# A four-layer graph network on one core: layer 2's update, its norm and layer 3's products as one written-out stage; zeroing moved beside layer 1's gathers

## The chip, the cores and the metric

One core of a Trainium2 chip. The metric is the device time of one execution in microseconds, as the median of several runs. Everything is float32.

## The reference, cut to what matters

x is 6250 x 128, with 106250 edges sorted by destination. Four layers, each added to x, each on h, the layer-normed x behind a relu:

```
h = relu(layernorm(x)); x += GAT(h)
h = relu(layernorm(x))
a_in  = segment_mean((h @ W_in.T + b_in)[src], dst)
a_out = segment_mean((h @ W_out.T + b_out)[dst], src)
gi = concat(a_in, a_out) @ w_ih.T + b_ih;  gh = h @ w_hh.T + b_hh
r = sigmoid(gi_r + gh_r); z = sigmoid(gi_z + gh_z); n = tanh(gi_n + r * gh_n)
x += (1 - z) * n + z * h
h = relu(layernorm(x))
x += sum over relations of mean(h[src]) @ rel_w[r].T
   + (h @ root_w[t].T + root_b[t]) for the node's type t (4 types, 7 relations)
h = relu(layernorm(x)); x += edge_attention(h, edge_attr)
```

The means of the second layer are linear, so the kernel sums h first and multiplies by W_in and W_out afterwards; a bias counts only for nodes that have edges.

## The kernel before

**Data.** The nodes are 50 blocks of 128 rows. x, h, `acc`, `aux` and `two_sums` (its first half is `aux2`) lie in SBUF for all blocks. Edges are 831 tiles of 128, run through as 880 steps: a step is a tile's part in one block.

**Stages.** `build` (from L1931) calls one method per stage, and each ends in `end_phase` (L160), which clears semaphores and puts a barrier over all engines. In order: `prepare` (L221), `gat_nodes` (L522), `gat_edges` (L871), `gat_output` (L1055), `scatter_out` (L1319), `gather_sum` for the incoming edges (L1114), `mean_in` (L1287), then `node_products` (L599) for W_in and W_out, `gru` (L1452), `norm` (L1549), `relation_nodes` (L1569), then `gather_sum` for the relations, a norm, the attention's products, `att_edges` (L1666) and `output`.

**Order of the work.** No planner: each engine has its own hand-written queue. `flow` (L769) and `steps` (L791) give every part of a stage a lag in blocks or steps, write out the first turns and put the rest in a hardware loop; `hold` is a wait on a semaphore. So an engine meets its operations in a fixed order, and one that waits holds up all behind it.

**What the change touches.** In `prepare`, ScalarE's queue loads x (L284), waits for a zero row (`nought`, L337) and issues 16 transfers (L286 to L289) that zero the eight scatter tables `t_out`; it then waits for x. VectorE works down a chain that ends at L419; two of its waits are for indirect fetches that GpSimd issues (L299, and seven at L303). In `gat_edges`, GpSimd issues 880 gathers (L725), SyncE loads index rows (L743), VectorE and TensorE work on 16-step batches, and ScalarE has two exponentials per batch (L940, L942), which wait for the running maximum. In `gat_output`, SyncE stores h to the table `t_h` in two halves (L1079), each behind a relu of ScalarE (L459), and waits for both to land (L1080). `scatter_out` begins with loads of index rows by SyncE (L743) for VectorE's selections (L752), and GpSimd waits there for the zeroing (L1362). `t_h` is read by the gathers of the incoming sums.

**The four stages.** `node_products` and `gru` copy a block's inputs to a staging tile (L480), transpose them on TensorE (L500), copy them back (L487) and multiply (L635, L1504). In `gru`, one product over K = 3 x 128 gives 512 columns (r, z, n from the inputs, n from h), VectorE adds the bias (L1522), ScalarE makes sigmoid (L1493) and tanh (L1497), VectorE the rest (L1529 to L1546). `norm` works on x as a whole: a reduction (L436), subtraction (L439), squares on ScalarE (L454), again a reduction (L443), a square root (L456) and a scaling (L448). `relation_nodes` multiplies each block of h by 7 x 128 and 4 x 128 columns (L1635), ScalarE copies the relation part out (L1615, two of 448 columns), SyncE stores it (L1601), VectorE adds the bias (L1652) and the four types' parts to x (L1660). Its banks are double, one set per parity of the block.

## Time and profile before

| | us |
|---|---|
| median of 3 runs (7066.94 to 7075.08) | 7072.77 |
| the profiled execution | 7077.4 |
| its span in the trace | 7075.6 |
| TensorE busy (matmuls) | 4652.5 |
| VectorE busy | 4207.4 |
| ScalarE busy | 1509.2 |
| GpSimd busy | 4798.9 |

The trace times every instruction from the start of the span. PE is TensorE, PEld its weight loads, DVE VectorE, ACT ScalarE, POOL GpSimd, SP SyncE; a q behind the name is the engine's queue of transfers. Busy time leaves out issuing transfers and waiting. A float32 product appears as two passes with a weight load each. The granted clock of TensorE is given as a share of 2.4 GHz. No stage overlaps another, since a barrier lies between.

### The profile page before, as it was taken

The page shows a single profiled execution, that of the slowest core. Times are in us where ns is not written, and L with a number is a line of the kernel's source. Part 1 is how long each engine was busy: PE and PEld are TensorE (multiplying, and loading weights), DVE is VectorE, ACT ScalarE, POOL GpSimd, SP SyncE. Part 2 cuts the span into 40 slices and gives each one's busy share as a digit, 9 for nine tenths or more (in the row PEclk, how much of TensorE's full clock was granted, in tenths as well). Part 3 has the DMA queues.
Part 4 walks back from the last instruction along what each step waited for, and adds up shares of the span by engine and source line. Part 5 has one row for each costly group of instructions (what it writes and reads, how often), then busy time and mean ns, then how long its engine had stood idle before and what let it go on. Part 6 is the DMA issues. An engine that isn't in the chain of part 4 may idle for free. (4 is left out here: it accounts for less than half of the span.)

```text
span 7075.6 us, 130400 instructions
## 1 busy us (share of the span) xinstructions
PE 4652.5 (66%) x21390; PEld 4135.5 (58%) x21391; DVE 4207.4 (59%) x12626; ACT 1509.2 (21%) x3781; POOL 4798.9 (68%) x4319
## 2 busy tenths in 40 slices
PE   1577777724554554547777768777777766767675
PEld 1577777624444444437777764367777755666664
DVE  4566666663333333335555555666666667888888
ACT  1100000022222222210000005410000026666664
POOL 0477777648888888877777760057777737777774
PEclk6555555556566666555555559865555558999997
DMA  8344444346666666654444430255655536666775
GB/s 204 90 103 105 105 105 105 80 97 108 109 107 107 109 107 106 107 84 135 136 133 139 137 108 6 92 157 155 157 154 156 156 87 194 196 195 197 201 199 148
DMA packets 773598, 915.30 MB, mean 129 GB/s; under 512 B 120432, under 2 KB 484336, under 8 KB 773408
## 3 DMA queue, kind: packets, MB, share of 16 engines
q1 hardware_dynamic: 482608, 590.99, 27.7%
q0 software_dynamic: 236704, 290.87, 24.2%
q10 hardware_dynamic: 54096, 31.69, 1.9%
q14 instruction: 166, 1.36, 0.1%
q8 instruction: 24, 0.39, 0.0%
HBM read 670.87 MB, written 242.20 MB: 129 GB/s over the span
## 5 line engine op out<-in xcount | busy, mean ns | idle before, releaser
L1359 POOL DMA_INDIRECT t_out<-two_sums,aux x880 | 1374.7, 1562 | 392.0 <-issue 187.8
L697 POOL DMA_INDIRECT aux<-t_rel,aux x831 | 841.6, 1013 | 696.7 <-DVE aux L1213 443.7
L725 POOL DMA_INDIRECT two_sums<-t_gat,two_sums x880 | 872.5, 991 | 470.3 <-DVE two_sums L949 202.4
L1402 PE MATMUL so_pe<-h_norm,aux 128*128 x1760 | 575.9, 430 | 874.1 <-DVE aux L752 874.1
L725 POOL DMA_INDIRECT two_sums<-t_sent,two_sums x880 | 899.8, 1022 | 364.2 <-issue 247.3
L1402 PEld LDWEIGHTS so_pe<-h_norm,aux 128*128 128x128 f32 x1760 | 469.1, 322 | 937.7 <-issue 937.7
L697 POOL DMA_INDIRECT aux<-t_h,aux x831 | 799.9, 963 | 261.6 <-DMA aux<-t_h,aux 138.1
L1188 PE MATMUL in_sum_p<-aux 128*128 x1760 | 688.7, 495 | 285.9 <-POOLq L696 206.2
L1188 PE MATMUL rel_sum_p<-aux 128*128 x1760 | 686.2, 494 | 141.1 <-POOLq L696 112.3
L929 PE MATMUL ge_po<-two_sums,h_norm 128*128 128x136 f32 x1760 | 697.2, 502 | 31.8 <-DVE acc L866 31.6
L1435 DVE SCALAR_TENSOR_TENSOR two_sums<-two_sums,aux 128x128 f32<-128x128 f32 x880 | 239.3, 292 | 763.2 <-DMA t_out<-two_sums,aux 736.6
L1188 PEld LDWEIGHTS in_sum_p<-aux 128*128 128x128 f32 x1760 | 461.7, 323 | 319.4 <-issue 314.9
L913 PEld LDWEIGHTS ge_pe<-target_scores,two_sums 128*128 128x128 f32 x1760 | 485.6, 333 | 179.0 <-issue 179.0
L1203 PEld LDWEIGHTS rel_sum_p<-inverse_counts,two_sums 128*128 128x128 f32 x1760 | 471.1, 328 | 160.3 <-issue 160.1
L1411 PE MATMUL so_pc<-two_sums 128*128 128x136 f32 x1760 | 563.1, 423 | 1.3 <-ACT two_sums L1392 1.3
L1188 PEld LDWEIGHTS rel_sum_p<-aux 128*128 128x128 f32 x1760 | 468.1, 326 | 161.5 <-issue 157.9
L1272 DVE TENSOR_TENSOR acc<-acc,in_sum_p 128x135 f32 x880 | 260.0, 295 | 429.6 <-PE in_sum_p L1194 327.2
L1795 PE MATMUL ae_po<-two_sums 128*128 128x132 f32 x1760 | 407.6, 319 | 146.5 <-DVE acc L866 142.7
L1392 ACT ACTIVATE two_sums<-so_pc 128x136 f32<-128x136 f32 x880 | 247.5, 281 | 1182.0 <-PE so_pc L1411 1173.1
L929 PEld LDWEIGHTS ge_po<-two_sums,h_norm 128*128 128x128 f32 x1760 | 472.8, 329 | 40.4 <-DVE acc L866 38.6
L913 PE MATMUL ge_pe<-target_scores,two_sums 128*128 x1760 | 401.3, 304 | 141.6 <-DVE two_sums L752 114.9
L1194 PEld LDWEIGHTS in_sum_p<-aux 128*128 128x128 f32 x1760 | 481.4, 334 | 0.0
(283 smaller groups left out, 9451.5 us busy)
## 6 DMA issues: line engine op xcount, KB each, us to landing
two_sums<-t_relrow SPq DMA_DIRECT2D x440, 256.0 KB
aux<-t_relrow SPq DMA_DIRECT2D x220, 256.0 KB
aux<-t_srcrow SPq DMA_DIRECT2D x220, 256.0 KB
t_sel<-aux SPq DMA_DIRECT2D x220, 256.0 KB
t_selT<-two_sums SPq DMA_DIRECT2D x220, 256.0 KB
two_sums<-t_selT SPq DMA_DIRECT2D x220, 256.0 KB
two_sums<-in_edge_t SPq DMA_DIRECT2D x880, 64.0 KB
two_sums<-t_sel SPq DMA_DIRECT2D x220, 256.0 KB
```

Source lines behind the costliest of these rows:

```text
L697: nc.gpsimd.indirect_dma_start(rows[:, r % R, :], None, table, bass.IndirectOffsetOnAxis(idx[:, r:r + 1], 0))\
L725: self.nc.gpsimd.indirect_dma_start(rows[:, at.k % R, :], None, table, bass.IndirectOffsetOnAxis(idx[:, at.k:at.k + 1], 0))\
L913: nc.tensor.matmul(psE[j][:, k * H:(k + 1) * H], self.matrix(selT, at.k), self.strg[:, bass.ds(b, 1), :], start=True, stop=True).then_inc( ...
L929: nc.tensor.matmul(psO[at.k % 4][:, 0:D + H], self.matrix(sel, at.k), rows[:, at.k, :], start=True, stop=True).then_inc(q["summed"], 1)
L1188: m = nc.tensor.matmul(o[:, 0:D], self.matrix(sel, at.k), rows[:, bass.ds(t % R, 1), :].rearrange("p o d -> p (o d)"), start=True, stop=True)
L1194: m = nc.tensor.matmul(o[:, D:D + R_], self.matrix(sel, at.k), self.matrix(hot, at.k, 8)[:, 0:R_], start=True, stop=True)
L1203: nc.tensor.matmul(psW[k // B][:, (k % B) * 8:(k % B + 1) * 8], self.matrix(selT, k), self.inv[:, bass.ds(b, 1), :], start=True, stop=True ...
L1272: v.tensor_tensor(a, a, psO[at.k % len(psO)][:, 0:width], ALU.add).then_inc(q["added"], 1)
L1359: nc.gpsimd.indirect_dma_start(self.t_out[r % TABLES], bass.IndirectOffsetOnAxis(idx[:, r:r + 1], 0), sums[:, r, :], None, compute_op=ALU. ...
L1402: nc.tensor.matmul(psE[k // B][:, (k % B) * D:(k % B + 1) * D], self.matrix(selT, k), self.hn[:, bass.ds(b, 1), :], start=True, stop=True) ...
L1411: nc.tensor.matmul(psC[at.k % 4][:, 0:136], self.matrix(same, at.k), vals[:, at.k, :], start=True, stop=True).then_inc(q["joined"], 1)
L1795: nc.tensor.matmul(psO[at.k // 2 % 2][:, j:j + D + H], self.matrix(sel, at.k), z[:, at.k, :], start=True, stop=True).then_inc(q["summed"], 1)
```

## The change

1. `prepare` no longer zeroes the tables. ScalarE issues one of the 16 pieces in `gat_edges`, ahead of the wait of each of the first 16 batches; its first four turns are written out for that.
2. `gat_output` no longer waits for the store of h. GpSimd waits for it at the start of the incoming sums.
3. `middle` replaces `node_products` for layer 2, `gru`, `norm` and `relation_nodes`. At its start W_in and W_out are multiplied by the gates' weights (`joint`), and the biases with them; a product with K = 101 rows of flags (`gate`) brings the biases in for each block. Inputs are transposed without staging copies. VectorE makes each block's statistics with bn_stats and bn_aggr, the square root runs once for ten blocks, and ScalarE norms a block in one operation, 15 rows behind. Then come the transpose of h (16 rows behind), the relation products (18), their copies (19). All rows are written out; a row is one pass through the parts of `rows_of`. The three banks of the relation products and the one of h's transpose are single; the gates' banks are double.

```diff
+        self.blanked = self.nc.alloc_semaphore("nought_made")
+        self.h_stored = self.nc.alloc_semaphore("h_stored")
...
-                act.wait_ge(blanked, 1)
-                for k, a, b in self.pieces_zeroed():
-                    act.dma_start(self.t_out[k].rearrange("(b p) d -> p b d", p=P)[:, a:b, :],
-                                  self.nought[:].rearrange("p (o d) -> p o d", o=1).broadcast_to([P, b - a, 136]))\
-                        .then_inc(self.zeroed, 16)
                 act.wait_ge(x_in, 16)
...
-                v.memset(self.nought[:], 0.0).then_inc(blanked, 1)
+                v.memset(self.nought[:], 0.0).then_inc(self.blanked, 1)
...
+                zeroed = []
                 def weights(at):
                     if at.k % Q == Q - 1:
                         b = self.batch(at, Q)
+                        if isinstance(b, int) and b < len(self.pieces_zeroed()):
+                            self.zero_piece(act, b)
+                            zeroed.append(b)
                         col = bass.ds(b + 1, 1)
                         hold(act, top["low"], b + 3, go)
                         nc.scalar.activation(cc[:, bass.ds(b, 1)], self.low[:, bass.ds(b, 1)], ACT.Exp,
                                              scale=-1.0, bias=self.low[:, col]).then_inc(q["cc"], 1)
                         nc.scalar.activation(rows[:, at.k - Q + 1:at.k + 1, D:D + H], lg[:], ACT.Exp,
                                              bias=self.low[:, col]).then_inc(q["exped"], 1)
-                self.steps(act, [(0, weights)], unit=R)
+                act.wait_ge(self.blanked, 1)
+                self.steps(act, [(0, weights)], unit=R, begin=len(self.pieces_zeroed()) * Q // R)
+                for n in range(len(zeroed), len(self.pieces_zeroed())):
+                    self.zero_piece(act, n)
...
-                    sp.dma_start(table[:, b, :], self.hn[:, b, :]).then_inc(sent, 16)
-                sp.wait_ge(sent, 32)
+                    sp.dma_start(table[:, b, :], self.hn[:, b, :]).then_inc(self.h_stored, 16)
...
+                if kinds:
+                    pool.wait_ge(self.h_stored, 32)
...
+    def zero_piece(self, act, n):
+        k, a, b = self.pieces_zeroed()[n]
+        act.dma_start(self.t_out[k].rearrange("(b p) d -> p b d", p=P)[:, a:b, :],
+                      self.nought[:].rearrange("p (o d) -> p o d", o=1).broadcast_to([P, b - a, 136]))\
+            .then_inc(self.zeroed, 16)
...
-    def gru(self):
...
+    def middle(self):
...
+        half, C, GN = R // 2, 2 * s.nb + 1, 10
+        LAG = GN + 5
...
+                for dst, src in ((wh[:], io["w_hh_t"]), (w[:, 0:R], io["rel_w_t"]), (w[:, R:R + W], io["root_w_t"]),
+                                 (rb[:], self.bcast_row(io["root_b"], W)), (typ[:], io["node_type_t"])):
+                    sp.dma_start(dst, src).then_inc(q["loaded"], 16)
+                for n_ in range(nb):
+                    hold(sp, q["rows_kept"], 2 * n_ + 2)
+                    sp.dma_start(table[n_], rows[n_ % 2][:]).then_inc(sent[n_ % 2], 16)
...
+                pe.wait_ge(q["flags"], 3)
+                nc.tensor.transpose(psH[0:C, 0:P], flags[:], self.ident[:]).then_inc(q["flags_turned"], 1)
+                pe.wait_ge(q["first_loaded"], 16 * 9)
+                for k, m in enumerate((w_in, w_out)):
+                    mm(psR[k][:, 0:N3], m, wi[:, k, :], start=True, stop=True).then_inc(q["joint_ps"], 1)
+                pe.wait_ge(q["made"], 5)
+                pe.wait_ge(q["constant"], 1)
+                mm(psR[2][0:C, 0:N3], b_in[:], wi[:, 0, :], start=True, stop=False)
+                mm(psR[2][0:C, 0:N3], b_out[:], wi[:, 1, :], start=False, stop=False)
+                mm(psR[2][0:C, 0:N3], unit[:], const[0:1, 0:N3], start=False, stop=True)
+                mm(psR[2][0:C, N3:4 * D], unit[:], const[0:1, N3:4 * D], start=True, stop=True).then_inc(q["joint_ps"], 1)
+                def turn(i):
+                    hold(pe, q["turned"], i - 1)
+                    for k, a in enumerate((self.acc[:, i, 0:D], self.aux2[:, i, 0:D], h_of(i))):
+                        m = nc.tensor.transpose(psT[i % 2][:, k * D:(k + 1) * D], a, self.ident[:])
+                    m.then_inc(q["turned_ps"], 1)
+                def product(i):
+                    if i == 0:
+                        pe.wait_ge(q["joint"], 4)
+                        pe.wait_ge(q["loaded"], 16 * 5)
+                    hold(pe, q["asked"], i - 1)
+                    hold(pe, q["turned"], i + 1)
+                    o, a = psG[i % 2], turned[:, i % 2, :]
+                    mm(o[:, 0:4 * D], gate[0:C, i, :], bias[:], start=True, stop=False)
+                    mm(o[:, 0:2 * D], a[:, 2 * D:N3], wh[:, 0:2 * D], start=False, stop=False)
+                    mm(o[:, N3:4 * D], a[:, 2 * D:N3], wh[:, 2 * D:N3], start=False, stop=False)
+                    mm(o[:, 0:N3], a[:, 0:D], joint[:, 0, :], start=False, stop=False)
+                    mm(o[:, 0:N3], a[:, D:2 * D], joint[:, 1, :], start=False, stop=True).then_inc(q["product"], 1)
+                def turn_h(i):
+                    hold(pe, q["normed"], i + 1)
+                    hold(pe, q["h_turned"], i)
+                    nc.tensor.transpose(psH[:, 0:D], h_of(i), self.ident[:]).then_inc(q["h_turned_ps"], 1)
+                def product_h(i):
+                    hold(pe, q["h_turned"], i + 1)
+                    hold(pe, q["rows_kept"], 2 * i)
+                    hold(pe, q["biased"], i)
+                    for k, (a, b) in enumerate(((0, half), (half, R), (R, R + W))):
+                        m = mm(psR[k][:, 0:b - a], h_turned[:, i % 2, :], w[:, a:b], start=True, stop=True)
+                    m.then_inc(q["h_product"], 1)
+                self.rows_of(nb, LAG + 5, [(0, turn), (1, product), (LAG + 1, turn_h), (LAG + 3, product_h)])
...
+                def copy(i):
+                    hold(act, q["product"], i - 1)
+                    hold(act, q["turned_ps"], i + 1)
+                    a.activation(turned[:, i % 2, :], psT[i % 2][:, 0:N3], ACT.Copy).then_inc(q["turned"], 1)
+                def gates(i):
+                    hold(act, q["updated"], i - 1)
+                    hold(act, q["product"], i + 1)
+                    a.activation(rz[:, i % 2, :], psG[i % 2][:, 0:2 * D], ACT.Sigmoid).then_inc(q["gates"], 1)
+                def candidate(i):
+                    hold(act, q["asked"], i + 1)
+                    a.activation(n[:, i % 2, :], t[:, i % 2, :], ACT.Tanh).then_inc(q["candidate"], 1)
+                def root(i):
+                    if last(i):
+                        g_ = group(i)
+                        hold(act, q["variance"], g_ + 1)
+                        a.activation(rstd[:, g_ * GN:i + 1], rstd[:, g_ * GN:i + 1], ACT.Sqrt).then_inc(q["root"], 1)
+                def norm(i):
+                    hold(act, q["scales"], group(i) + 1)
+                    a.activation(h_of(i), x_of(i), ACT.Relu, scale=rstd[:, i:i + 1], bias=shift[:, i:i + 1])\
+                        .then_inc(q["normed"], 1)
+                def copy_h(i):
+                    hold(act, q["h_product"], i - 1)
+                    hold(act, q["h_turned_ps"], i + 1)
+                    a.activation(h_turned[:, i % 2, :], psH[:, 0:D], ACT.Copy).then_inc(q["h_turned"], 1)
+                def keep(i):
+                    hold(act, sent[i % 2], i // 2 * 16)
+                    hold(act, q["h_product"], i + 1)
+                    for k in range(2):
+                        a.activation(rows[i % 2][:, k * half:(k + 1) * half], psR[k][:, 0:half], ACT.Copy)\
+                            .then_inc(q["rows_kept"], 1)
+                self.rows_of(nb, LAG + 5, [(LAG + 4, keep), (LAG + 2, copy_h), (0, copy), (1, gates), (2, candidate),
+                                           (3, root), (LAG, norm)])
...
+                v.tensor_tensor(gate[0:C], flags_turned[:].rearrange("p (o n) -> p o n", o=1).broadcast_to([C, nb, P]),
+                                here[:].rearrange("p (b o) -> p b o", o=1).broadcast_to([C, nb, P]), ALU.mult)\
+                    .then_inc(q["joint"], 1)
...
+                def moment(i):
+                    hold(dve, q["updated"], i + 1)
+                    hold(dve, q["moments"], i - 1)
+                    v.bn_stats(stats[:, i % 2, :], x_of(i)).then_inc(q["stats"], 1)
+                    hold(dve, q["stats"], i + 1)
+                    v.bn_aggr(moments[:, i, :], stats[:, i % 2, :]).then_inc(q["moments"], 1)
+                    if last(i):
+                        own_ = slice(group(i) * GN, i + 1)
+                        hold(dve, q["moments"], i + 1)
+                        v.tensor_scalar(rstd[:, own_], moments[:, own_, 1], EPS_LN, None, ALU.add)\
+                            .then_inc(q["variance"], 1)
+                def scale(i):
+                    if last(i):
+                        own_, k = slice(group(i) * GN, i + 1), group(i) + 1
+                        hold(dve, q["root"], k)
+                        v.reciprocal(rstd[:, own_], rstd[:, own_]).then_inc(q["inverse"], 1)
+                        hold(dve, q["inverse"], k)
+                        v.scalar_tensor_tensor(shift[:, own_], moments[:, own_, 0], -1.0, rstd[:, own_], ALU.mult,
+                                               ALU.mult).then_inc(q["scales"], 1)
...
+                self.rows_of(nb, LAG + 6, [(LAG + 4, root_bias), (2, ask), (3, update), (3, moment), (4, scale),
+                                           (LAG + 5, root_add)])
+    def rows_of(self, count, lag, parts):
+        for i in range(count + lag):
+            for behind, f in parts:
+                if 0 <= i - behind < count:
+                    f(i - behind)
...
-    def relation_nodes(self):
...
-            self.node_products("a", [self.acc, self.aux2],
-                               [(0, io["W_in_t"], [io["b_in"]], self.gin, self.aux, None),
-                                (1, io["W_out_t"], [io["b_out"]], self.gout, self.aux2, None)])
-            self.end_phase()
-            self.gru()
-            self.end_phase()
-            self.norm("norm2")
-            self.end_phase()
-
-            self.relation_nodes()
+            self.middle()
```

## Rows read from the trace of the kernel before

**Rows 1.** The page's first line: the span.

```profile
span 7075.6 us, 130400 instructions
```

**Rows 2.** Busy us by stretch (PE, PEld, DVE, ACT, POOL), PEclk, DMA share, GB/s.

```profile
0.00:113.20 113.20, 12.48 (x31) 6.91 (x32) 33.13 (x83) 0.04 (x2) 10.36 (x17) 0.74 1.17 289
...
238.80:1409.70 1170.90, 874.64 (x3685) 821.10 (x3685) 714.96 (x2092) 33.57 (x111) 872.49 (x880) 0.50 0.42 102
...
4228.00:4277.20 49.20, 42.57 (x300) 38.02 (x300) 31.25 (x104) 38.15 (x152) 0.00 (x0) 0.89 0.03 6
...
4495.10:4651.40 156.30, 135.97 (x350) 60.96 (x350) 101.12 (x254) 67.27 (x200) 0.00 (x0) 0.96 0.39 153
6400.00:6800.00 400.00, 283.03 (x1932) 249.50 (x1933) 343.51 (x893) 267.38 (x455) 307.37 (x304) 0.95 0.70 199
```

**Rows 3.** The timeline of the preparation: start us, us, engine, line [idle before].

```profile
3.00 109.16 ACTq L287 DMA_DIRECT2D t_out<-nought  x16
...
42.47 1.46 DVE L402 TENSOR_SCALAR acc<-acc,h_norm 128x128 f32<-128x128 int32 x7 [5.90 <-DMA acc<-in_tile_rows,h_norm]
...
52.53 1.09 DVE L419 TENSOR_TENSOR mask<-mask,h_norm 128x896 f32<-128x896 f32 x1
```

**Rows 4.** The gathers of layer 1's edges, line L725: ns min/median/max, first and last start.

```profile
L725 POOL DMA_INDIRECT two_sums<-t_gat,two_sums x880: 938/944/1438, 239.8 to 1379.2; - x176
```

**Rows 5.** Waits from 262 to 1400 us: engine and line, releaser, us, times, longest.

```profile
POOL two_sums L725 <- issue: 187.7, 616, 0.3
...
DVE two_sums L713 <- issue: 32.3, 10, 3.3
```

**Rows 6.** DMA issues, KB where known, median us to landing.

```profile
t_out<-two_sums,aux POOLq DMA_INDIRECT x880, 3.4
...
acc<-in_tile_rows,h_norm POOLq DMA_INDIRECT x7, 6.2
```

**Rows 7.** The preparation's seven fetches, line L303: ns min/median/max.

```profile
L303 POOL DMA_INDIRECT acc<-in_tile_rows,h_norm x7: 942/998/1506, 27.7 to 36.4; - x7
```

**Rows 8.** The timeline from h's relus to the scatter's first selection.

```profile
1479.58 2.87 ACT L459 ACTIVATE h_norm<-h_norm 128x3200 f32<-128x3200 f32 x1 [0.53 <-DVE h_norm L448]
...
1496.40 0.49 DVE L752 TENSOR_SCALAR aux<-aux,partition_index 128x512 f32<-128x512 f32 x1 [3.22 <-DMA aux<-t_relrow]
```

**Rows 9.** The timeline of TensorE, in the gates' stage and in the relations' stage.

```profile
4324.41 0.49 PE L500 MATMUL gru_pt<-ident,acc 128*128 128x128 f32 x3
4324.74 2.74 PE L1504 MATMUL gru_po<-acc 128*128 128x512 f32 x6
...
4559.95 0.27 PE L1627 MATMUL rel_pt<-ident,aux 128*128 128x128 f32 x1
4560.27 2.60 PE L1635 MATMUL rel_po<-aux 128*128 128x448 f32 x6
4562.71 0.27 PE L1627 MATMUL rel_pt<-ident,aux 128*128 128x128 f32 x1
```

**Rows 10.** The timeline of VectorE and ScalarE in the same two stages.

```profile
4328.13 0.28 DVE L1529 TENSOR_TENSOR gru_t<-gru_gates,gru_sums 128x128 f32<-128x128 f32 x1
...
4329.38 0.29 DVE L1546 TENSOR_TENSOR x_res<-x_res,gru_t 128x128 f32 x1
...
4559.43 0.69 DVE L1652 TENSOR_TENSOR root_g<-rel_po,aux 128x512 f32<-128x512 f32 x1 [0.32 <-DVE x_res L1660]
...
4560.04 1.83 DVE L1660 SCALAR_TENSOR_TENSOR x_res<-root_g,own_type,x_res 128x128 f32 x4
...
4562.91 0.98 ACT L1615 ACTIVATE aux<-rel_po 128x448 f32<-128x448 f32 x2 [1.34 <-PE rel_po L1635]
```

**Rows 11.** The timeline: a 6400-element operation, and a table load of ScalarE.

```profile
4220.29 6.83 DVE L1310 TENSOR_TENSOR acc<-acc,aux 128x6400 f32<-128x6400 f32 x1
...
4288.33 1.28 ACT L1493 ACT_TABLE_LOAD   x1
```

**Rows 12.** The timeline of SyncE's queue: the first loads of the gates' stage.

```profile
4280.02 0.80 SPq L1477 DMA_DIRECT2D acc<-in_w_ih_t  x2
```

265 lines of the change are left out of this document (109 added, 156 removed).

## The prediction

> **What bounds the kernel now.** I read the span first [rows 1]: 7075.6 us, and the profiled execution took 7077.4 us. The runs shown have a median of 7072.8 us, 4.6 us less, so a sum made on the trace is carried over by taking 4.6 us off. Then the busy time by stage [rows 2]. Stages are divided by barriers, so they add up, and a stage is worth what ends last in it. Three of them are touched: preparation, the seam between layer 1's output and the scatter, and the four stages from 4228.0 to 4651.4 us. A fourth, layer 1's edges, receives work.
>
> In preparation no engine works after 54 us, yet the next stage starts at 113.2 us. The timeline shows why [rows 3]: ScalarE's queue spends 109.2 us issuing 16 zeroing transfers, while the DMA share is above 1 and the rate 289 GB/s [rows 2]. Each issue waits for the transfer ahead, and the barrier waits for ScalarE.
>
> In layer 1's edges GpSimd is the limit. Its 880 gathers start at 239.8 to 1379.2 us, one per 1.296 us [rows 4], and before nearly each it sat only 0.3 us [rows 5]. ScalarE is busy 33.6 of 1170.9 us.
>
> In the four stages TensorE works at its higher level: clock 0.89 and 0.96 of 2.4 GHz in the first and the last [rows 2].
>
> **Part 1, zeroing leaves preparation.** What then ends last is VectorE's last operation, now at 52.53 + 1.09 = 53.6 us [rows 3]. Its chain gets shorter too: of two waits for indirect fetches, one is shown, 5.90 us [rows 3]; such a fetch lands in 6.2 us here and in 3.4 us for the scatters of a quieter stage [rows 6]. Two times 2.8 is 5.6 us. So the stage ends near 54.2 - 5.6 = 48.6 us with its barrier. I take 63 us saved, bounded by 59 (nothing shortened) and 66. The load of x stays; it stands ahead of the zeroing in the same queue.
>
> **Part 2, the 16 pieces go into layer 1's edges.** ScalarE issues one ahead of each of its first 16 batches. A batch is 16 gathers, 20.7 us; a piece takes 109.2/16 = 6.8 us even under back-pressure, and behind it on ScalarE are only that batch's two exponentials, whose users, VectorE and then TensorE, run 18 and more steps later. So the queue is covered; without that cover each batch would lose up to 6.8 us. The pieces are done by about 600 us, and the scatter waits for them only at 1492 us. The DMA share rises from 0.42 by 0.3 for these batches.
> What could suffer is the gathers. Preparation shows seven fetches under saturated DMA: 27.7 to 36.4 us, 1.45 us apart, median 0.998 us and shortest 0.942 [rows 7], against a median of 0.944 in the edges [rows 4], where the longest is 1.438 as well. The bounds are 0 and 256 x (1.45 - 1.296) = 39 us. The medians differ by 0.05 us and the DMA is saturated for a third of the time (6.8 of 20.7 us): 256 x 0.05 / 3 = 4 us, which I take.
> The Trainium skill (DMA: Bandwidth & Descriptors, "Issuing engines are not separate DMA queues") says transfers issued by any engine share the same 16 DMA engines, which speaks against hiding anything this way. By it alone the price would be up to the whole transfer time; the trace agrees on sharing (the fetch landing above) but shows GpSimd's issuing, not the transfers, as the limit of that stage.
>
> **Part 3, h awaited later.** The last relu ends at 1479.58 + 2.87 = 1482.5 us and releases the second half of the store. VectorE's first selection of the next stage starts at 1496.40 us after 3.22 us of waiting for a load [rows 8], so that stage began by 1493. Without the landing, and with a barrier of some 1.5 us, it begins about 9 us sooner. But the next stage's loads go through the same queue, SP's, behind 3.2 MB of h, so they land about when h does (1492) or 1 us later. I take 4 us; bounds 0 and 9. The later wait is 1.7 ms after the store: nothing.
>
> **Part 4, one stage instead of four.** It replaces 4651.4 - 4228.0 = 423.4 us. The products with W_in and W_out are folded into the gate weights, the biases become one more product, the staging copies go, and the norm runs in groups of ten blocks behind the update. TensorE has left:
> - front of a block: three transposes, 0.33 us (4324.41 to 4324.74 [rows 9]); products of 512 + 256 + 128 + 384 + 384 = 1664 columns. The relation product, 448 + 448 + 512 = 1408 columns, takes 4560.27 to 4562.71 = 2.44 us, so 1664 take 2.88. Sum 3.21 us.
> - back: one transpose, 0.32 us (4559.95 to 4560.27), and 2.44: 2.76 us.
> VectorE: the update runs from L1529 to the end of L1546, 4328.13 to 4329.67 = 1.54 us; the two new statistics operations are in no row: between nothing and 0.46 each (a quarter of L1660's 1.83), I take the upper half, with a wait about 0.7 for both. The back part is 0.61 from L1652's start to L1660's, 1.83, and a wait of 0.3: 2.74 us [rows 10]. Sum 5.0, under TensorE's 5.97 per full row. ScalarE: 0.98 us for the two keeps of 448 columns, and five narrower operations under 0.49 each, so at most 3.4. The square roots bring some ten table loads of 1.28 us [rows 11], which its 2.5 us of slack per row cover.
> So TensorE bounds the rows:
> - start: 14 loads from SP, two of which took 0.80 us to issue [rows 12], and 3.4 us to land: 10 us; VectorE's gate table of 6400 elements takes 6.8 us [rows 11] beside them; then the bias products at half clock and ScalarE's copy: 15.4 us; the first rows at the lower level add 2.5: 18.
> - 17 rows with front only: 17 x 3.21 = 55. 33 full rows: 33 x 5.97 = 197.
> - 17 rows with back only. Here the relation banks are single: keep waits for the product, the next transpose for the copy that stands behind keep on ScalarE. From the start of a product 2.64 us to keep's start (4560.27 to 4562.91 [rows 9, 10]), 0.98 keep, 0.3 for the copy, 0.4 for transpose and weights: 4.3 x 17 = 73.
> - last row: VectorE 0.6 + 2 x 2.1, then the barrier: 6.
> Sum 349, taken as 350: it saves 73 us. The bounds: back rows of 4.0 and no cold rows, 335; stalls of 0.4 us in each row, 375.
>
> **The sum.** 63 - 4 + 4 + 73 = 136 us; 7077.4 - 136 = 6941, and on the runs' median 6937 us.
>
> **Rivals.**
> A. The clock falls in the back-only rows. TensorE then works 2.8 of 4.3 us. For it: layer 1's edges sit at 0.50 with TensorE busy 75%. Against: the attention stage holds 0.95 at 71% [rows 2]. Price: 17 x 2.6 = 44 us more, 6981. The Trainium skill (TensorE: Matmul & The Clock Gate, "Part 4: PE-mode transpose") adds that transposes do not count as activity for the gate; no row here separates them.
> B. The gathers are slowed by the pieces: the bound of part 2, 35 us more than the 4 taken, 6972. If the transfer time simply added, 16 x 6.8 = 109 us, 7042, with no gain left in preparation; against it stands GpSimd as the limit [rows 5].
> C. Written-out code starves an engine: the sequencer must be fed some fifty rows of instructions that no loop repeats. The trace has such stalls where the long loop of layer 1's edges returns: ten of up to 3.3 us on VectorE [rows 5]. Nothing returns in the new stage, which speaks against; ten of them on the engine that bounds would be 33 us, 6970.
> D. Slower than before: the new stage never leaves the lower level of 1.2 GHz, as layer 1's edges do. Then TensorE's 3.21 and 2.76 double: 50 x 3.21 + 50 x 2.76 = 298 us more, 7235. It decides from 136 us lost, that is when nearly half of the stage runs at that level. Against it: the old stages hold means of 0.89 and 0.96 with their starts in them, and with more gaps than the new one.
> E. The change does not do what it says in preparation: something else holds that barrier till 113 us. Then 73 us are left, 7000. Nothing but ScalarE is active after 54 us, so it gets no chance of its own.
>
> **How the numbers follow.** Forecast 0.66, A 0.10, B 0.11 (0.02 of it for the additive case), C 0.08, D 0.02, and 0.03 for a better result than the bounds. The forecast's own range: 16 us of stage bounds, 5 of the seam and 4 of the zeroing below, 25 above: 6910 to 6965. To hold 8 in 10 it reaches up to A, B and C: 6905 to 6985. All but D lie more than 0.2% (14 us, what a measurement of this kernel can tell from no change) under 7073: faster 0.97, same 0.01, slower 0.02.
>
> **What the changed profile would show.** Preparation ends near 49 us with ScalarE's queue empty; the zeroing issues stand between 239 and 600 us and gathers there stay 1.30 us apart; the first selection of the scatter waits some 8 us for its load where it waited 3.2; the new stage lasts 350 us with TensorE over 95% busy in its middle, rows 6 us apart there and 4.3 at the end, clock near 1. It would be wrong if VectorE, not TensorE, is without gaps in the middle (rows over 6.3 us), if the end rows show clock 0.5, or if gathers beside the pieces are over 1.4 us apart.

## The result and the profile after

The median of three runs fell from 7072.77 to 6896.69 us (6893.80 to 6902.26), a ratio of 0.9754 with a 95% interval of 0.9732 to 0.9776. That is 176 us less, where 136 were summed, and 8 us under 6905, the lower end of the range. The profiled execution took 6896.69 us with a span of 6894.9. First the busy time by stage, in the columns of [rows 2]:

```profile
0.00:49.10 49.10, 12.47 (x31) 6.89 (x32) 33.13 (x83) 0.05 (x2) 10.36 (x17) 1.00 0.47 136
...
176.90:1355.20 1178.30, 870.85 (x3685) 818.97 (x3685) 715.38 (x2092) 33.59 (x111) 873.31 (x880) 1.00 0.51 126
1355.20:1429.70 74.50, 1.33 (x4) 0.99 (x4) 65.73 (x36) 18.84 (x9) 0.00 (x0) 0.50 0.06 16
1429.70:3102.50 1672.80, 819.54 (x3520) 756.59 (x3520) 640.39 (x2862) 382.09 (x1320) 1378.62 (x880) 0.63 0.67 107
...
4176.30:4501.70 325.40, 291.04 (x1013) 163.55 (x1013) 205.99 (x683) 140.19 (x368) 0.00 (x0) 0.99 0.20 77
4501.70:5585.10 1083.40, 863.08 (x3520) 783.79 (x3520) 710.11 (x2252) 0.00 (x0) 822.32 (x831) 0.50 0.60 157
5585.10:6894.90 1309.80, 884.75 (x5860) 780.93 (x5860) 1098.85 (x2719) 814.53 (x1426) 887.42 (x880) 0.90 0.65 182
4240.00:4420.00 180.00, 180.00 (x646) 103.98 (x645) 122.38 (x422) 88.26 (x236) 0.00 (x0) 1.00 0.20 80
```

The same view of the kernel before, of the stages that the prediction took as unchanged and of the seam:

```profile
4651.40:5754.40 1103.00, 864.78 (x3520) 785.74 (x3520) 707.43 (x2251) 0.00 (x0) 841.62 (x831) 0.50 0.59 154
5754.40:7075.60 1321.20, 879.01 (x5860) 776.01 (x5860) 1094.97 (x2719) 814.22 (x1426) 899.80 (x880) 0.90 0.64 180
1409.70:1492.80 83.10, 1.34 (x4) 1.00 (x4) 65.71 (x35) 18.84 (x9) 0.00 (x0) 0.50 0.14 40
1492.80:3154.70 1661.90, 823.98 (x3520) 760.02 (x3520) 639.92 (x2862) 382.60 (x1320) 1374.66 (x880) 0.62 0.66 106
```

Stage by stage: preparation 113.2 to 49.1 (64.1 less), layer 1's nodes 2.2 more, edges 1170.9 to 1178.3 (7.4 more), output 8.6 less and scatter 10.9 more, the four stages 423.4 to one of 325.4 (98.0 less). And two stretches that nothing touched are shorter: the relations' sums by 19.6, all behind them by 11.4.

**Preparation.** What ends last is VectorE's operation at 47.02 + 1.09 = 48.1 us, and ScalarE's queue has nothing left to issue. The chain is shorter by its two waits for fetches, as forecast: 5.90 us became 3.01, and 2.59 became nothing. After the stage's last operation comes the next one's first load:

```profile
47.02 1.09 DVE L416 TENSOR_TENSOR mask<-mask,h_norm 128x896 f32<-128x896 f32 x1
49.07 0.36 SPq L540 DMA_DIRECT2D gat<-in_W_proj  x1
```

**The pieces** are issued in 0.4 us each, some 22 us apart, with no sign of the 6.8 us of [rows 3]:

```profile
176.87 0.43 ACTq L1328 DMA_DIRECT2D t_out<-nought  x1
...
202.46 0.38 ACTq L1328 DMA_DIRECT2D t_out<-nought  x1
...
226.39 0.38 ACTq L1328 DMA_DIRECT2D t_out<-nought  x1
```

**The seam.** From the last relu's end to the first scatter it was 1504.25 - 1482.45 = 21.8 us; now it is 1447.98 - 1427.95 = 20.0. The other profiles agree: 21.4 to 22.3 us where the store is awaited, 17.9 to 19.7 where it is not and SyncE stores h. The stage begins sooner, and its first load needs 4.83 us to be issued behind the store of h; VectorE waits 10.33 us where it waited 3.22 [rows 8]:

```profile
1425.08 2.87 ACT L456 ACTIVATE h_norm<-h_norm 128x3200 f32<-128x3200 f32 x1 [0.53 <-DVE h_norm L445]
1427.97 0.77 SPq L1084 DMA_DIRECT2D t_h<-h_norm  x1
1429.63 4.83 SPq L740 DMA_DIRECT2D aux<-t_relrow  x1
...
1440.36 0.49 DVE L749 TENSOR_SCALAR aux<-aux,partition_index 128x512 f32<-128x512 f32 x1 [10.33 <-DMA aux<-t_relrow]
...
1447.98 1.63 POOL L1372 DMA_INDIRECT t_out<-two_sums,aux  x1 [128.90 <-ACT two_sums L1405]
```

**The new stage.** TensorE is busy 180.00 of 180 us in its middle, VectorE 122.38, ScalarE 88.26. A full row of TensorE:

```profile
4301.82 0.27 PE L1574 MATMUL mid_ph<-ident,h_norm 128*128 128x128 f32 x1
4301.93 2.53 PE L1581 MATMUL mid_pr<-aux,two_sums 128*128 128x448 f32 x6
4304.29 0.27 PE L1555 MATMUL mid_pt<-ident,acc 128*128 128x128 f32 x1
...
4304.62 1.02 PE L1565 MATMUL mid_pg<-aux,two_sums 101*128 101x512 f32 x2
...
4306.78 0.81 PE L1569 MATMUL mid_pg<-aux 128*128 128x384 f32 x2
4307.43 0.27 PE L1574 MATMUL mid_ph<-ident,h_norm 128*128 128x128 f32 x1
```

Starts, not durations, are to be read here, since the next product enters before the last has ended. Row to row it is 4307.43 - 4301.82 = 5.61 us: one transpose takes 0.11 (4301.82 to 4301.93), the relation product 2.36, three transposes 0.33, the gates' products 2.81. In the rows with back parts only, TensorE and ScalarE take turns:

```profile
4441.24 0.30 PE L1574 MATMUL mid_ph<-ident,h_norm 128*128 128x128 f32 x1 [1.39 <-ACT two_sums L1622]
4441.38 2.59 PE L1581 MATMUL mid_pr<-aux,two_sums 128*128 128x448 f32 x6
4445.36 0.30 PE L1574 MATMUL mid_ph<-ident,h_norm 128*128 128x128 f32 x1 [1.39 <-ACT two_sums L1622]
```
```profile
4444.07 0.98 ACT L1628 ACTIVATE aux<-mid_pr 128x448 f32<-128x448 f32 x2 [2.59 <-PE mid_pr L1581]
4444.93 0.28 ACT L1622 ACTIVATE two_sums<-mid_ph 128x128 f32<-128x128 f32 x1
```

From the product at 4441.38 it is 2.69 us to the copies, 1.14 to the end of the copy of h's transpose (the two overlap a little), 0.15 to the next transpose and 0.14 from there to the next product: 4.12. The stage then adds up: 13.0 to the first product, 17 front-only rows of 3.13, 33 full rows of 5.605, 17 back-only rows in 69.0, a tail of 5.2. This execution had a good start: the granted clock rose from 0.50 to 1.00 at 4184.6 us, 8 us into the stage. In `after_again` below it rose 13 us into it and the stage took 327.0 us, in `pad_after` 21 us into it and 330.4.

### The profile page after: what moved, and what is told of

Its sections match the earlier page's. It is cut to its first block and busy times, and to the rows that moved or that the text cites. A ratio compares the mean times of both kernels' runs of the same rounds, so it can differ in the third digit from the quotient of the medians.

```text
span 6894.9 us, 127554 instructions
## 1 busy us (share of the span) xinstructions
PE 4604.7 (67%) x21303; PEld 4126.0 (60%) x21304; DVE 4153.1 (60%) x12588; ACT 1449.8 (21%) x3492; POOL 4772.2 (69%) x4319
## 5 line engine op out<-in xcount | busy, mean ns | idle before, releaser
L694 POOL DMA_INDIRECT aux<-t_rel,aux x831 | 822.3, 990 | 598.6 <-DVE aux L1219 345.6
L722 POOL DMA_INDIRECT two_sums<-t_sent,two_sums x880 | 887.4, 1008 | 364.6 <-issue 246.1
L1194 PEld LDWEIGHTS in_sum_p<-aux 128*128 128x128 f32 x1760 | 462.2, 323 | 320.5 <-issue 315.7
L1209 PE MATMUL rel_sum_p<-inverse_counts,two_sums 128*128 x1760 | 416.3, 311 | 118.5 <-DVE two_sums L749 107.6
```

Source lines behind the costliest of these rows:

```text
L694: nc.gpsimd.indirect_dma_start(rows[:, r % R, :], None, table, bass.IndirectOffsetOnAxis(idx[:, r:r + 1], 0))\
L722: self.nc.gpsimd.indirect_dma_start(rows[:, at.k % R, :], None, table, bass.IndirectOffsetOnAxis(idx[:, at.k:at.k + 1], 0))\
L1194: m = nc.tensor.matmul(o[:, 0:D], self.matrix(sel, at.k), rows[:, bass.ds(t % R, 1), :].rearrange("p o d -> p (o d)"), start=True, stop=True)
L1209: nc.tensor.matmul(psW[k // B][:, (k % B) * 8:(k % B + 1) * 8], self.matrix(selT, k), self.inv[:, bass.ds(b, 1), :], start=True, stop=True ...
```

## The experiments

Fifteen kernels ran, four of them (`zero_at_once`, `zero_twice`, `vector_extra`, `h_by_scalar`) on a chip where the kernel before took 7079.64 us in its one run, against 7068 to 7073 on the others. Where a later stage's length could differ by itself, I read marks in the trace: the first start of each series of gathers.

### The three parts alone

`zero_only`, `h_only` and `middle_only` make one numbered part of the change each on the kernel before, with 4, 10 and 4 runs on one chip; `before_again` is the kernel before once more.

> Only the zeroing is moved (parts 1 and 2). Theory (each part keeps to its own stage): preparation 64 us shorter, layer 1's edges some 7 us longer, the rest as before: 7077 - 57 = about 7016 us. Rival (the 11 us that the scatter gained in length and the 20 us that the relation sums lost come with the zeroing): the scatter stage takes 1673 instead of 1662 us, or the relation sums 1083 instead of 1103.

> Only the store of h is awaited later (part 3). Theory: the output stage of layer 1 becomes 8.6 us shorter, and the scatter stage longer by up to the same, since its first loads queue behind the store: 7068 to 7077 us by the trace's count, a gain of 0 to 5 us. Rival (the scatter's 11 us more are not from this part): the scatter stays at 1662 us and the whole gain is 9 us.

> Only the one written-out stage (part 4). Theory (rows are bounded by TensorE's bare passes, 5.6 us, and the start is 5 us shorter than summed): the stage lasts 325 us as in the full change, 98 less, whatever else is there; 6979 us with the later stages as before. Rival 1 (the relation sums and the attention's edges are faster because of this stage: 31 us): 6948. Rival 2 (the stage itself depends on the other parts): it lasts over 335 us.

> The kernel before once more, for its stages. Theory A (the lengths of the sums are fixed by the program): relation sums 1103 us within 2, attention edges within 3, scatter within 3 of the first profile. Theory B (they vary from execution to execution by 10 to 20 us and cancel in the total): one of them is off by more than 8 us.

Measured: before 7068.07 us; zeroing alone 7017.34, ratio 0.9930 (0.9914 to 0.9947); h alone 7065.81, 0.9999 (0.9989 to 1.0008), nothing that can be measured; the new stage alone 6956.02, 0.9843 (0.9827 to 0.9860); `before_again` had a span of 7068.1. The stage alone brings 112 us where its own length fell by 97 (to 326.7), so some of what the untouched stages gained belongs to it. The zeroing brings 51 where preparation gave 64. In its trace the gathers of the edges start at 177.8 to 1318.1 us, 1140.3 us apart, against 1139.4 [rows 4] and 1137.1 to 1141.2 in the other five profiles that zero in the preparation; so the gathers lose 3 us at most. Behind the last of them it is 36.5 us to the stage's end, and 30.4 to 30.6 in those six. `before_again` answers neither theory: its relations' sums are 5 us shorter than before's (table below), more than A's 2 and less than B's 8. So differences of some 5 us in one stage between two single profiles are not read as effects here.

### What bounds the new stage

`no_bias_rows` leaves the product of flags and biases out of every block (and so the gates' biases), and reorders the rest, so that each range of columns is opened by one of them:

```diff
-                    mm(o[:, 0:4 * D], gate[0:C, i, :], bias[:], start=True, stop=False)
```

> The kernel after the change, with the product of flags and biases (K = 101, 512 columns) left out of each of the 50 blocks of the new stage; so the biases of the gates are missing. Theory A, TensorE bounds the front-only and the full rows: 512 columns last 512 x 1.667 = 0.85 us (a row of 3072 columns and four transposes lasts 5.6 us), so front-only rows go from 3.13 to 2.28 us, full rows from 5.61 to 4.75, the stage is 42 us shorter, 283 us, and the span 6853. Theory B, the chain product, sigmoid, VectorE, tanh, VectorE over two banks bounds the front-only rows: those stay near 3.1 and the stage is only 28 us shorter. Theory C, VectorE (3.8 us busy in a full row) or ScalarE bounds the full rows: less than 14 us.

Measured: 6853.02 us, span 6851.2. Front-only rows 2.28 us, full rows 4.75, TensorE again without gaps: theory A, row by row. That the span agrees to 2 us is luck. The stage took 287.7 us, 38 less where 42 were forecast, since the granted clock rose 21 us into it and not 8; 6 us more fell away in other stages.

`vector_extra` makes one 0.69 us addition of VectorE twice in each row.

> The kernel after the change, with the addition of the root's bias (512 wide, 0.69 us on VectorE) made twice in each of the 50 blocks. Theory A (TensorE bounds the full rows, 5.61 us against 3.8 busy on VectorE): full rows stay within 0.05 us of 5.61; the back-only rows, where the next product waits for this addition and for ScalarE's copies, grow by 0 to 0.3 us; the last row by 0.9; the stage by under 7 us, span under 6903. Theory B (VectorE's fixed order with the chain over sigmoid and tanh is the limit): each row 0.69 to 0.9 longer, 33 to 45 us, span over 6928.

Measured: 6944.87 us, which looks like theory B and is not. From the first relation product to the last gates' product it is 177.74 us in both kernels (4251.55 to 4429.29, and 4245.84 to 4423.58): full rows do not change. Most back-only rows grow from 4.12 to 4.26 us; one takes 4.95 and one 5.88, where the granted clock fell to 0.50 for 3.4 us (4439.7 to 4443.1). The stage took 336.3 us, 11 more, where theory A allowed 7: 5 of them lie ahead of the first relation product, where the clock rose 20 us into the stage. The larger part of the 48 us on the span stands in stages that were not touched, but whose loops lie behind the added instructions: between the marks of the table below 13 us in the relations' sums (gathers of 1006 ns on average instead of 990) and 23 behind them (1035 instead of 1008). In this run and in `zero_twice` the median gather is 947 ns for 944; that is a small part of it, since `zero_twice` shows neither of the two. A span alone would have pointed to the wrong engine.

`drain` reorders the back parts, and lets each of ScalarE's two copies wait for its own piece of the product (that edit is not printed here):

```diff
-                    hold(pe, q["rows_kept"], 2 * i)
-                    hold(pe, q["biased"], i)
                     for k, (a, b) in enumerate(((0, half), (half, R), (R, R + W))):
+                        if k < 2:
+                            hold(pe, q["rows_kept"], 2 * i - 1 + k)
+                        else:
+                            hold(pe, q["biased"], i)
...
-                self.rows_of(nb, LAG + 5, [(0, turn), (1, product), (LAG + 1, turn_h), (LAG + 3, product_h)])
+                self.rows_of(nb, LAG + 5, [(0, turn), (1, product), (LAG + 3, product_h), (LAG + 1, turn_h)])
```

> The kernel after the change, with another order in the back parts of the new stage: on TensorE the relation product goes ahead of the next transpose of h, each of its three pieces waits for its own bank alone, and each copy of ScalarE starts when its own piece is done. Theory A (the back-only rows of 4.12 us are set by the single banks: product, both copies, copy of h's transpose, transpose, product): they shrink to what TensorE needs, 2.5 to 2.9 us, 17 rows x 1.4 = 20 to 27 us, stage 300 us, span 6871; the full rows stay 5.6. Theory B (the back-only rows are set by VectorE's 0.69 + 1.48 with its waits, or by the store of 0.46 MB per row): they stay over 3.6 us, gain under 9 us. Theory C (the finer waits break up TensorE's stream in the full rows): rows of 5.7 and more, span over 6890.

Measured: 6871.23 us, span 6869.5. But for two near their start (3.71 and 4.30 us), the back-only rows now follow each other in 2.47 us, with no wait left on TensorE:

```profile
4440.46 0.27 PE L1574 MATMUL mid_ph<-ident,h_norm 128*128 128x128 f32 x1
4440.57 2.53 PE L1583 MATMUL mid_pr<-aux,two_sums 128*128 128x448 f32 x6
4442.93 0.27 PE L1574 MATMUL mid_ph<-ident,h_norm 128*128 128x128 f32 x1
```

From the first relation product to the last it is 226.0 us against 250.4, 24 less; the span fell by 25. Theory A: the single banks, with the order of TensorE and ScalarE on them, set these rows. Which of the three edits did how much was not separated.

### The pieces beside the gathers

`zero_twice` sends each piece a second time to tables that nobody reads; `zero_at_once` issues all 16 ahead of the first batch:

```diff
-                        if isinstance(b, int) and b < len(self.pieces_zeroed()):
-                            self.zero_piece(act, b)
-                            zeroed.append(b)
+                        if isinstance(b, int) and b == 0:
+                            for n in range(len(self.pieces_zeroed())):
+                                self.zero_piece(act, n)
+                                zeroed.append(n)
```

> The kernel after the change, with each of the 16 pieces followed by a second transfer of the same size to tables that nobody reads: 109 us of transfers more beside the first 16 batches. Theory A (free beside the gathers, but for their fetches): edges 1178 +- 4 us, span 6895 to 6901. Theory B (the gathers share the DMA engines and pay: rival B of the prediction): 256 gathers x 0.05 to 0.15 us, 13 to 39 us more. Theory C (transfer time simply adds): 109 us more.

> The kernel after the change, with all 16 zeroing pieces issued ahead of batch 0 of layer 1's edges where one stood ahead of each of 16 batches. Theory A (GpSimd's issuing bounds the edges, the queue of ScalarE is what must be kept free): ScalarE is held for up to 109 us, as in the preparation before, so the first 5 batches' exponentials come late; the 16 to 32 rows ahead cover some 20 to 40 us, the edges last 60 to 90 us longer than the 1178 of after, span 6955 to 6985. Theory B (the ring takes all 16 at once beside gathers, 0.4 us each): nothing is lost, edges 1178 and span within 6 us of 6895. The gathers' mean stays near 992 ns if transfers do not hinder them, and is over 1050 in the first 100 of them if they do.

Measured: `zero_twice` 6949.24 us. From the first gather of the edges to the first scatter it is 1314.7 us against 1270.1 in after: 45 more, about one of them from the longer median gather (`vector_extra`, which has it too, takes 1271.2). None of the three theories names the price right. VectorE shows where it arises; its waits at one line in the first 420 us of the edges, first of before, then after, then `zero_twice`:

```profile
DVE acc L866 <- issue: 2.0, 1, 2.0
```
```profile
DVE acc L863 <- issue: 57.1, 14, 4.6
```
```profile
DVE acc L864 <- issue: 103.4, 14, 8.4
```

"Issue" is a wait whose end no semaphore explains. It comes 14 times, some 4 us each in after and up to 8.4 with the transfers doubled. The trace has its cause in the instructions that VectorE's sequencer carries out by itself. Ahead of these operations it loads the next block numbers from the row `step_block` in SBUF into registers (TENSOR_LOAD). The same three kernels and stretches; count, ns min/median/max, first and last start:

```profile
L810 DVEq TENSOR_LOAD <-step_block x37: 1840/1848/2090, 272.6 to 647.0; - x37
```
```profile
L807 DVEq TENSOR_LOAD <-step_block x36: 1840/1862/4532, 213.9 to 595.3; - x36
```
```profile
L808 DVEq TENSOR_LOAD <-step_block x31: 1841/1873/8207, 215.8 to 590.5; - x31
```

In after, 13 of the 36 loads take 3.8 to 4.5 us, and each of the 13 starts 4.5 to 4.9 us behind the issue of one of the last 13 pieces (the load at 255.07 us takes 4.53 us, and VectorE's "issue" wait ends at 259.82). In before none takes over 2.1 us; in `zero_twice` 15 of 31 take over 3. So VectorE waits for its own register loads, and the zeroing beside them lengthens them. It is not late code: in nine of the 13 waits no packet of the instruction queue moves. What a load inside SBUF shares with transfers to the tables is not shown. The 57 and 103 us are not all lost, since at the same line VectorE waited 78 us for TensorE in before, 48 in after and 39 in `zero_twice`; together that is 80, 105 and 142 us.

With one piece per batch this is covered (326 gathers start in those 420 us); with two it is not (302 gathers). `zero_at_once` took 6930.73 us: ScalarE was held for 108 us, as in the preparation before, and 40 us of that reached the stage's end (1310.3 us between the same marks), where theory A had 60 to 90. So its mechanism holds, with a better cover than I gave it: about 68 us.

```profile
176.84 108.14 ACTq L1329 DMA_DIRECT2D t_out<-nought  x16
```

### The seam

`h_by_scalar` lets ScalarE's queue store h.

> The kernel after the change, with h stored to its table by ScalarE's queue instead of SyncE's, each half behind its relu as before. In after the first load of the scatter took 4.83 us to issue behind that store and VectorE waited 10.33 us for it. Theory A (the queue: loads stand behind h in SyncE's queue): the load lands 2 to 3 us after the stage's start, the first scatter comes 10 to 12 us after it instead of 18.3, span 6888 +- 3. Theory B (the 16 DMA engines are busy with h whatever the queue): the first scatter comes 16 us or more after the start, span within 3 us of 6895. Either could be hidden by the phase of later loops, so the length from the last relu of h to the first scatter is what decides (20.0 us in after).

```profile
1427.90 0.93 ACTq L1090 DMA_DIRECT2D t_h<-h_norm  x1
1429.73 0.34 SPq L742 DMA_DIRECT2D aux<-t_relrow  x1
...
1436.00 0.49 DVE L751 TENSOR_SCALAR aux<-aux,partition_index 128x512 f32<-128x512 f32 x1 [5.87 <-DMA aux<-t_relrow]
```

Measured: issued in 0.34 instead of 4.83 us, the load lets VectorE start 4.4 us sooner, and it is 16.1 instead of 20.0 us from the relu's end to the first scatter (1444.0). It still waits 5.87 us, so the two theories hold in part: the queue costs 4 us; that the busy DMA engines cost the rest was not separated. The time was 6897.87 us and can't tell these 4 us: the span of 6896.1 lies between after's 6894.9 and the 6900.3 of `after_again`, the same kernel once more, and these two alone differ by 5 us from the attention's first gather on (1220.8 and 1225.9, here 1227.4).

### Why untouched stages moved

In the relations' sums and the attention GpSimd issues its gathers back to back with 0.30 us between them, and a gather takes 0.94 us unless it starts while a wide operation of VectorE runs; then it is mostly longer, by up to half a microsecond. In the relations' sums of before, 178 of 238 lengthened gathers begin within VectorE's 0.69 us operations of 512 elements and 59 within its 0.48 us ones; together they cost 57 us. Each of these ends 0.81 to 0.83 us behind the end of that operation; some 60 gathers more begin within one and keep their 0.94 us. After the change it is 180 gathers and 38 us. So the question is what moved VectorE's operations against the gathers. `pad_before` and `pad_after` add 40 fulfilled waits on VectorE and 24 on TensorE ahead of the relations' loops, `pad_attention` 40 on VectorE alone ahead of the attention's loop:

```diff
                 dve.wait_ge(q["consts"], 50)
-                dve.wait_ge(top["low"], 2)
+                for _ in range(41):
+                    dve.wait_ge(top["low"], 2)
```

> The kernel before, with 40 waits on VectorE and 24 on TensorE that are already fulfilled, ahead of the loops of the relations' sums; nothing else. It asks why the sums of the relations, whose code and data were not touched, lasted 1103 us before and 1083 after the change (gathers of 1013 against 990 ns on average; 1006 to 1008 in the other kernels with the old stages, 987 with the new stage alone). Theory A, where the loops lie in the instruction stream decides at which phase VectorE's wide operations meet the starts of the gathers: the shift moves the mean by 5 ns or more from 1006 to 1013, up or down. Theory B, it is something that the new stage leaves behind other than the place of the code: the mean stays between 1003 and 1014.

> The kernel after the change with the same 40 and 24 fulfilled waits ahead of the loops of the relations' sums. Theory A (place of the loops in the instruction stream): the mean of the gathers there leaves 987 to 990 ns by 5 ns or more, and the span moves by 4 us or more from 6895. Theory B (something else that the new stage leaves behind): it stays between 985 and 993 ns, span within 3 us of 6895.

> The kernel before, with 40 fulfilled waits more on VectorE alone, ahead of its loop in the attention stage. Theory A (a shift of VectorE's loop by 40 instructions moves it over a boundary of the instruction buffer, so that it is fetched again in each turn): the attention lasts 100 to 135 us longer as in the kernel with both shifts ahead of the relations' sums (1362 against 1232 us from its first gather to the end), the instruction queue carries about 120 packets more than 166, and the relations' sums keep their gathers of 1006 to 1013 ns; span about 7195. Theory B (there it was the shift of TensorE's code, or of both): attention within 10 us of 1232, instruction packets 166, span 7065 to 7080.

Measured, us between the marks:

| kernel | relations' gathers, mean ns | first gather there to first of attention | from there to the end |
|---|---|---|---|
| before | 1013 | 1190.7 | 1232.8 |
| before_again | 1006 | 1185.7 | 1231.5 |
| h_only | 1008 | 1187.2 | 1232.9 |
| zero_only | 1007 | 1186.2 | 1226.8 |
| middle_only | 987 | 1169.0 | 1228.6 |
| after | 990 | 1171.8 | 1220.8 |
| after_again | 993 | 1174.7 | 1225.9 |
| drain | 990 | 1172.9 | 1220.9 |
| pad_after | 1014 | 1192.7 | 1221.6 |
| pad_before | 1018 | 1197.5 | 1351.3 |
| pad_attention | 1006 | 1185.6 | 1344.1 |

`pad_after` took 6919.05 us: 64 waits that hold nothing up take 18 to 24 us in the relations' sums, 21 to 27 ns per gather, against the table's four unpadded profiles with the new stage. `pad_before` moves the mean from 1006 to 1013 ns up to 1018, little more than the kernels before differ among themselves. `pad_before` took 7198.91 and `pad_attention` 7181.45 us: the attention, whose code is the same, lasts 111 to 120 us longer, and in the second with a shift of VectorE alone. VectorE's longest waits there, in `pad_attention`:

```profile
DVE two_sums L713 <- issue: 109.7, 24, 6.1
DVE h_norm L1845 <- issue: 67.2, 24, 3.6
```

Before, L713 had 9.1 us in 24 waits. The queue of instructions (packets, MB, share) says what VectorE waits for. In the stretch from 6000 to 6500 us, all within the attention, it has this row in `pad_attention`, and in before and after it carries nothing there:

```profile
q14 instruction: 54, 0.44, 0.3%
```

Over the whole span it is, in before and in `pad_before`:

```profile
q14 instruction: 166, 1.36, 0.1%
```
```profile
q14 instruction: 286, 2.34, 0.1%
```

120 packets or 0.98 MB more: in each of some 25 turns of VectorE's loop code is fetched again, and two places of the loop wait for it. The times of the packets in `pad_attention` say so one by one: each of the 24 waits at L713 has two packets of 8192 bytes within it, the second ending 1.5 to 1.9 us before the operation starts, and each of the 21 waits at L1845 over 2.5 us has one. The Trainium skill (Runtime: NRT & Kernel Launch, "Instruction fetch mechanics") says that an engine's instruction memory is filled in 16 KiB blocks, two of them for all but TensorE, and that a taken branch to a block outside waits for it. This trace is in keeping with it: 0.98 MB over 25 turns is 39 KB, or 2.4 such blocks a turn; the size of the memory itself no run here shows. What is shown is that the place of a loop in the instruction stream decides, and that the price is paid in waits for fetched code. That the relations' 20 us come from the same fetch is not shown: no instruction packets are added there (171 in after and in `pad_after`), and how the shift changes the phase of VectorE against GpSimd stays open.

### A version that beats both

`best` joins `drain` and `h_by_scalar`; `after_again` is the kernel after, on the same chip.

> The kernel after the change, with the reordered back parts of the new stage and h stored by ScalarE's queue. Theory A (both gains are real and add): stage 24 us shorter, seam 4 us shorter: 6897 - 28 = 6869, give or take 8 us for the phases of the relations' sums and the attention; ratio to before 0.971 to 0.973, clearly under that of after. Theory B (the later stages' phases swallow it): 6885 or more.

> The kernel after the change, unaltered, for the comparison on one chip: ratio to before 0.9755 +- 0.001. If the 31 us outside the touched stages came from the execution and not from the build, the ratio would vary up to 0.980.

Measured over five rounds, before at 7068.74: `best` 6874.64 us, ratio 0.9727 (0.9713 to 0.9740); `after_again` 6902.15 us, 0.9767 (0.9754 to 0.9781). The intervals do not overlap; `best` is 27.5 us faster, near the 28 of theory A. The profiled executions had spans of 6868.5 and 6900.3.

## Why the prediction was right and where it was not

**The bound and the stages.** Right: preparation waited for ScalarE's queue alone, GpSimd bounds the edges, TensorE the new stage (`no_bias_rows`, `vector_extra`, `drain`).

**Part 1**, 63 us: 64.1, with VectorE's chain 5.5 us shorter where 5.6 was taken, by the two waits that were named.

**Part 2**, 4 us lost: 7.4 in the stage, and by another way, so the near number is luck. The price per gather was taken from the seven fetches of the preparation, 1.45 us apart [rows 7], as if the zeroing beside them had lengthened them. In after they have no zeroing beside them and are as long and as far apart:

```profile
L300 POOL DMA_INDIRECT acc<-in_tile_rows,h_norm x7: 942/991/1511, 25.1 to 33.8; - x7
```

The series of gathers is longer by 3 us at most; the rest stands behind its last gather, 34.7 to 39.5 us ahead of the stage's end in nine profiles with the pieces spread as in after, and 30.4 to 30.6 in six without. What the pieces lengthen is VectorE's register loads, but those do not explain this rest: `zero_at_once` has it as well (38.3 us) with one load over 3 us. Its cause stays open.

**Part 3**, 4 us: 1.8 between relu and first scatter, nothing in the time. Right that the loads stand behind h in SyncE's queue. By the stages the output and the scatter together even took 2.3 us more, since the series of scatters took 1645.0 us in this execution against 1641.1; in `after_again` it took 1641.8.

**Part 4**, 350 us: 325.4. The mechanism was right, the sizes of the terms were not. Full rows: 33 x 5.605 = 185 where 197 stood. The prediction took 0.32 us for one transpose from the start of one to the start of a product behind it, which must have held some 0.2 us of waiting; [rows 9] has three in 0.33. In the same way the 2.44 for the product held 0.08 that is not needed in a dense stream. Start: 13.0 where 18 stood; this is in part luck, since the 2.5 us of rows at the lower clock were there in other executions of the same stage (up to 5 us in `pad_after`). Back-only rows: 69 where 73 stood. Front-only rows 53 where 55 stood, the tail 5 where 6 stood. In all 24.6 us.

**The steps that failed** are two, and the result needs both. The first is part 4's terms for TensorE's rows and start, 24.6 us too long. The second is the sum: it takes every stage that the diff does not touch as unchanged, and these gave 31 us, 19 from the relations' first gather to the attention's and 12 behind it. With either alone the result would have been inside the range, at 6912 or 6906. The 31 us are not all repeatable: between `before_again` and `after_again` it is 11 and 6 us. In the table's four unpadded profiles with the new stage the relations' stretch is 11 to 22 us shorter than in the four without it; behind it the two groups overlap (1220.8 to 1228.6 and 1226.8 to 1232.9), so the size of a gain there is not known. That the place of the code can make a difference of the relations' size is shown by `pad_after`; that it made this one is argued, and how it would is open. The other stages went the other way by 12 us together (layer 1's nodes, edges and seam, and the incoming sums). What a shift of code can do to a loop of gathers (20 us) or to a loop that is then fetched again in each turn (120 us) stood in none of the rivals, and 120 us the other way would have left 56 of the gain.

**The rivals.** A and D: the granted clock stayed at 1.00 from 4193 us to the stage's end; only in `vector_extra` did it fall in the back-only rows, for 3.4 us. B: 0.8 us in the gathers. C: TensorE has no gap in the new stage's full rows; code that comes late did cost time, but in a loop of VectorE (`pad_attention`). E: ended at 49.1.

## What to carry to other kernels

Take the length of an operation in a stream from start to start where the trace shows no wait between, and divide a run of equal ones. After a change in straight-line code, look at the later loops that it moved: count the packets of the instruction queue and each loop's waits for "issue" before believing any gain or loss of a per cent. Behind a wait for "issue" look for a register load of the engine's own sequencer, and only then for late code. Read an experiment by marks around its stage, not by its span, and profile the unchanged kernel twice to know what two executions differ by.

## What was not expected of the hardware

Forty waits that were already fulfilled cost 112 us when they moved a loop of VectorE, with 120 instruction packets more. Transfers of 1.7 MB in ScalarE's queue held VectorE, which reads nothing of them: a register load of its sequencer takes 1.85 us, up to 4.5 beside a piece and up to 8.2 beside two. A gather that is lengthened by a wide operation of VectorE ends 0.81 to 0.83 us behind it. Layer 1's edges show a granted clock of 1.00 after and 0.50 in the kernel with the zeroing alone, and last 1178.3 and 1178.4 us: at either level the stage is GpSimd's.
